# Expert row lists from one-hot products, with gathers and scatters inside the chunk loop of a mixture-of-experts stage

### What does this kernel compute?

```python
x = x + gnn0(layernorm(x), edge_attr, edge_index)         # x1, 1250 x 512
h = layernorm(x)                                          # h1
probs = softmax(h @ router_w.T)                           # 8 experts
weights, chosen = top_k(probs, 2)
weights = weights / (sum(weights) + 1e-9)
for each node and each of its two experts e:              # 2500 picks
    o = relu(h @ w1[e].T + b1[e]) @ w2[e].T + b2[e]       # 512 -> 256 -> 512
x = x + sum over the two picks of weights * o             # x2
x = x + gnn1(layernorm(x), edge_index)                    # x3
x = x + ffn1(layernorm(x))
```

### What was edited?

The fill, the early scatters and the plain token load and store go. Each normed tile is stored twice in plain order to `picked_rows` (row = 125 + pick x 1250 + node). VectorE makes, for each tile and pick, one row of zeros and a one for each node from its rank modulo 128 and one from its expert and its rank divided by 128, the second times the row number; TensorE multiplies the two, and the sum over all picks is a table of 128 partitions by 96 columns whose element is the row that belongs in that place (0 where none does). GpSimd copies three columns of it for each chunk and gathers 128 rows with each; the results are scattered with the same numbers to `expert_rows`, and unused places go to spare rows behind it. Behind the loop SyncE reads both picks of each tile back in plain order. The computation of the pick weights moves behind the loop on VectorE. The diff, cut to its core:

```diff
@@ -45,8 +45,11 @@
...
-EXPERT_ROWS = -(-NODES // CHUNK) * CHUNK
-SLOT_ROWS = (EXPERTS + 1) * EXPERT_ROWS
+PARTS = -(-NODES // CHUNK)
+COLUMNS = EXPERTS * PARTS * SUB
+SPARE_COLUMNS = COLUMNS + PARTS * SUB
+PICKS = 2 * TILES
+PICK_ROWS = TP * (1 + PICKS)
@@ -74,9 +77,11 @@
...
+        jobs += [("index", g) for g, (_, _, at) in enumerate(GROUPS) if at + 1 == t]
         if t >= LAG:
             jobs.append(("h1_T", t - LAG))
-    jobs += [("router", len(GROUPS) - 1), ("rank", len(GROUPS) - 1)]
+    last = len(GROUPS) - 1
+    jobs += [("router", last), ("index", last - 1), ("rank", last), ("index", last)]
@@ -401,13 +420,13 @@
...
-            def rows(self):
+            def column(self):
...
+                eng.reg_mul(self.more, self.more, PARTS)
                 eng.reg_add(self.more, self.more, self.part)
-                return eng.snap(eng.snap(self.more, min_val=0, max_val=SLOT_ROWS // CHUNK - 1) * CHUNK)
+                return eng.snap(eng.snap(self.more, min_val=0, max_val=SPARE_COLUMNS // SUB - 1) * SUB)
@@ -520,8 +539,17 @@
...
-            sp.dma_start(slots.rearrange("(p r) (h d) -> p (r h) d", p=P, h=2), zeros[:, :].bitcast(F32).unsqueeze(1)
-                         .broadcast_to([P, 2 * SLOT_ROWS // P, D // 2])).then_inc(cleared, 16)
+            sp.dma_start(picked_rows[0:TP, :].rearrange("p (h d) -> p h d", h=2), zeros[0:TP, :].bitcast(F32).unsqueeze(1)
+                         .broadcast_to([TP, 2, D // 2])).then_inc(dummy_set, 16)
+
+            def by_pick(rows):
+                return rows[TP:PICK_ROWS, :].rearrange("(k t p) d -> t p k d", k=2, t=TILES)
+
+            for t in range(TILES):
+                sp.wait_ge(h1_ready, t + 1)
+                for at, to in ((0, MAIN), (MAIN, TP)):
+                    sp.dma_start(by_pick(picked_rows)[t, at:to, :, :], H[at:to, t, :].unsqueeze(1).broadcast_to([to - at, 2, D]))\
+                      .then_inc(h1_stored, 16)
             emptied(sp, ("update", TILES - 1))
@@ -529,38 +557,28 @@
...
-            def load_tokens(s, chunk):
-                sp.dma_start(tok[s], slots[bass.ds(chunk.rows(), CHUNK), :].rearrange("(p r) d -> p r d", p=P))\
-                  .then_inc(tok_in[s], 16)
-
             n_rounds = chunk_rounds(sp)
...
             with sp.Fori(0, n_rounds) as i:
                 for s in range(2):
                     expert = ahead.weights()
-                    sp.wait_ge(tok_T[s], i * KT + KT)
-                    load_tokens(s, ahead)
                     sp.wait_ge(moe_copied[s], i * 3 + (3 + s))
                     load_weights(s, expert)
                     ahead.advance()
-                    sp.dma_start(slots[bass.ds(done.rows(), CHUNK), :].rearrange("(p r) d -> p r d", p=P), moe_o[s])\
-                      .then_inc(moe_stored[s], 16)
-                    done.advance()
             for s in range(2):
-                sp.wait_ge(moe_stored[s], n_rounds * 16 + 16)
-                sp.wait_ge(tok_in[s], n_rounds * 16 + 16)
+                sp.wait_ge(moe_stored[s], n_rounds * (16 * SUB))
+            sp.sem_inc(moe_landed, 1)
+            for s in range(2):
+                sp.wait_ge(tok_in[s], n_rounds * (16 * SUB) + 16 * SUB)
                 sp.wait_ge(moe_in[s], n_rounds * 48 + 48)
             sp.wait_ge(moe_drained, 1)
-            sp.sem_inc(moe_landed, 1)
+            for t in range(TILES):
+                for at, to in ((0, MAIN), (MAIN, TP)):
+                    sp.dma_start(back[t][at:to, :, :], by_pick(expert_rows)[t, at:to, :, :]).then_inc(gathered[t], 16)
@@ -645,44 +665,55 @@
...
-            def scatter(t):
-
-                for k in range(2):
-                    pl.indirect_dma_start(slots[:, :], bass.IndirectOffsetOnAxis(ap=place_of[k][:, t:t + 1], axis=0),
-                                          H[:, t, :], None).then_inc(scattered, 16)
-
-            waiting = []
+            pl.wait_ge(split_lo, 2 * TILES)
+            pl.wait_ge(split_used, 2 * TILES)
+            pl.iota(iota_row, pattern=[[1, P]], base=0, channel_multiplier=0,
+                    allow_small_or_imprecise_dtypes=True).then_inc(consts, 1)
+            pl.iota(no_row, pattern=[[1, SPARE_COLUMNS]], base=PICK_ROWS, channel_multiplier=0,
+                    allow_small_or_imprecise_dtypes=True).then_inc(consts, 1)
             for t in range(TILES):
                 inv_std("update", t)
-                if waiting:
-                    scatter(waiting.pop(0))
                 scale_and_shift("x1", t)
-                for g, (ts, _, at) in enumerate(GROUPS):
-                    if at == t + 1:
-                        if g == 0:
-                            pl.wait_ge(cleared, 16)
-                        pl.wait_ge(placed, g + 1)
-                        waiting += ts
-                if waiting:
-                    scatter(waiting.pop(0))
-            for t in waiting:
-                scatter(t)
-            for g, (ts, _, at) in enumerate(GROUPS):
-                if at > TILES:
-                    pl.wait_ge(placed, g + 1)
-                    for t in ts:
-                        scatter(t)
             emptied(pl, ("update", TILES - 1))
             pl.wait_ge(pool, 6)
             pl.tensor_scalar(eyeps, ident[0:TP, 0:TP], eps1, None, ALU.mult).then_inc(pool, 1)
-            pl.wait_ge(moe_landed, 1)
+
+            def take_list(to, table, chunk, count):
+
+                pl.tensor_copy(to, table[:, bass.ds(chunk.column(), SUB)]).then_inc(listed, 1)
+                chunk.advance()
+                pl.wait_ge(listed, count)
+                pl.sem_inc(passed, 1)
+
+            def gather(s, chunk, count):
+
+                take_list(fetch_list[s], row_index, chunk, count)
+                for r in range(SUB):
+                    pl.indirect_dma_start(tok[s][:, r, :], None, picked_rows[:, :],
+                                          bass.IndirectOffsetOnAxis(ap=fetch_list[s][:, r:r + 1], axis=0)).then_inc(tok_in[s], 16)
+
+            n_rounds = chunk_rounds(pl)
+            ahead, done = Chunk(pl, "ahead"), Chunk(pl, "done")
+            pl.wait_ge(dummy_set, 16)
+            pl.wait_ge(h1_stored, 32 * TILES)
+            pl.wait_ge(index_ready, 1)
+            gather(0, ahead, 1)
+            gather(1, ahead, 2)
+            pl.wait_ge(index_ready, 2)
+            with pl.Fori(0, n_rounds) as i:
+                for s in range(2):
+                    pl.wait_ge(tok_T[s], i * KT + KT)
+                    gather(s, ahead, i * 4 + (3 + 2 * s))
+                    for r in range(SUB):
+                        n = SUB * s + r
+                        pl.wait_ge(moe_copied[n % 2], i * 3 + (n // 2 + 2))
+                        if r == 0:
+                            take_list(store_list[s], store_index, done, i * 4 + (4 + 2 * s))
+                        else:
+                            pl.sem_inc(passed, 1)
+                        pl.indirect_dma_start(expert_rows[:, :], bass.IndirectOffsetOnAxis(ap=store_list[s][:, r:r + 1], axis=0),
+                                              moe_o[s][:, r, :], None).then_inc(moe_stored[s], 16)
             for t in range(TILES):
-                if t >= 2:
-                    scale_and_shift("x2", t - 2)
-                for k in range(2):
-                    pl.indirect_dma_start(back[t][k], None, slots[:, :],
-                                          bass.IndirectOffsetOnAxis(ap=place_of[k][:, t:t + 1], axis=0)).then_inc(gathered[t], 16)
-            for t in range(TILES - 2, TILES):
                 scale_and_shift("x2", t)
@@ -1080,18 +1111,37 @@
...
-                for k in range(2):
-                    ins = nc.vector.scalar_tensor_tensor(out=place_of[k][:, these], in0=top_f[:, these, k], scalar=float(EXPERT_ROWS),
-                                                         in1=rank_of[k][:, these], op0=ALU.mult, op1=ALU.add)
-                    if k == 0:
+                block, column, row = rank_block[:, :, these], rank_column[:, :, these], rank_row[:, :, these]
+                chain(nc.vector.tensor_scalar(block, ranks_of[:, :, these], 1.0 / P, 0.5 / P - 0.5, ALU.mult, ALU.add))
+                chain(nc.vector.tensor_scalar(block, block, TO_INT, TO_INT, ALU.add, ALU.subtract))
+                did(nc.vector.scalar_tensor_tensor(out=column, in0=top_f[:, these, :].rearrange("p t k -> p k t"),
+                                                   scalar=float(PARTS * SUB), in1=block, op0=ALU.mult, op1=ALU.add))
+                chain(nc.vector.scalar_tensor_tensor(out=row, in0=block, scalar=-float(P), in1=ranks_of[:, :, these],
+                                                     op0=ALU.mult, op1=ALU.add))
+                for j, (k, t) in enumerate((k, t) for k in range(2) for t in ts):
+                    did(nc.vector.tensor_scalar(row_hot[g % 2][j], iota_row, rank_row[:, k, t:t + 1], None, ALU.is_equal))
+                    ins = nc.vector.tensor_scalar(column_hot[g % 2][j], iota_row[:, 0:COLUMNS], rank_column[:, k, t:t + 1],
```

(127 more changed lines are left out.)

### What did one profiled run look like?

How to read it: one execution, slowest core, us unless ns; L and a number is a source line. 1 busy time by engine, 2 the same in 40 slices (tenths; PEclk the granted TensorE clock), 3 DMA queues, 4 the chain that set the end, 5 groups by cost and what they waited for, 6 DMA issues and landing times.

```text
span 923.1 us, 14660 instructions
## 1 busy us (share of the span) xinstructions
PE 738.9 (80%) x5060; PEld 457.8 (50%) x5060; DVE 485.3 (53%) x1421; ACT 192.8 (21%) x358; POOL 198.2 (21%) x223
## 2 busy tenths in 40 slices
PE   1388989989859799973499970669999999799864
PEld 1255556555548583442355540448755455455431
DVE  6298989988794117773133332555033202340988
ACT  5022221111122001221000000122233312343113
POOL 3001000000016002257000004554000000120698
PEclk9999999999998899875599995679999999989788
DMA  9899989999979997025657774234420000400003
GB/s 226 303 365 362 360 334 387 378 347 365 340 265 337 367 349 262 1 68 153 220 160 248 248 248 125 85 84 175 159 115 1 0 1 0 180 6 1 0 0 112
DMA packets 61538, 178.55 MB, mean 193 GB/s; under 512 B 9537, under 2 KB 37185, under 8 KB 50200
## 3 DMA queue, kind: packets, MB, share of 16 engines
q1 hardware_dynamic: 52504, 167.30, 50.8%
q0 software_dynamic: 8960, 10.29, 4.2%
HBM read 135.25 MB, written 42.28 MB: 192 GB/s over the span
## 4 chain that ended last, share of the span: by engine, by line
PE 59%; DMA 18%; DVE 9%; POOL 6%; issue 4%; ACT 2%; SPq 1%; DVEq 0%; POOLq 0%; ACTq 0%
PE psum L1286 15%; DMA X<-in_edge_attr 12%; PE psum L1407 9%; PE psum L1337 6%; PE psum L1530 5%; PE psum L1541 4%; DVE late L1234 4%; PE psum L1586 4%; PE psum L1488 4%; PE psum L1326 3%; DMA HT<-slots,W 3%; POOL slots L651 3%; PE psum L1342 2%; POOL ln_rs L626 2%; PE psum L1520 1%
## 5 line engine op out<-in xcount | busy, mean ns | idle before, releaser
L1337 PE MATMUL psum<-X 128*32 128x128 f32 x1728 | 60.4, 282 | 41.7 <-DMA X<-in_edge_attr 31.5
L626 POOL TENSOR_TENSOR ln_rs<-ln_ve,small 125x1 f32<-125x1 f32 x60 | 45.0, 750 | 226.1 <-DVE ln_ve L893 224.3
L1407 PE MATMUL psum<-AT,hi 125*128 125x500 f32 (+1 forms) x240 | 61.1, 394 | 36.6 <-ACT hi L738 35.1
L958 DVE TENSOR_SCALAR spare<-U,X 128x200 bf16<-128x200 f32 x328 | 83.5, 319 | 0.0
L1337 PEld LDWEIGHTS psum<-X 128*32 128x32 f32 x1728 | 46.0, 112 | 62.9 <-DMA X<-in_edge_attr 41.6
L1407 PE MATMUL psum<-AT,lo 125*128 125x500 f32 (+1 forms) x240 | 59.6, 389 | 15.5 <-DVE lo L1021 15.5
L1407 PEld LDWEIGHTS psum<-AT,hi 125*128 125x128 f32 x240 | 45.2, 216 | 47.3 <-ACT hi L738 31.6
L1286 PE MATMUL psum<-HT,W 128*128 128x417 f32 (+1 forms) x192 | 67.3, 512 | 0.0
L730 ACT ACTIVATE X<-psum 128x128 f32<-128x128 f32 x81 | 22.4, 277 | 196.7 <-PE psum L1337 196.7
L1286 PE MATMUL psum<-HT,late 128*128 128x417 f32 (+1 forms) x144 | 57.2, 553 | 3.2 <-DVE late L1234 2.3
L1407 PEld LDWEIGHTS psum<-AT,lo 125*128 125x128 f32 x240 | 44.5, 212 | 24.7 <-DVE lo L1021 17.5
(11 more groups left out here) (238 smaller groups left out, 1219.2 us busy)
## 6 DMA issues: line engine op xcount, KB each, us to landing
X<-in_edge_attr SPq DMA_DIRECT2D x54, 1024.0 KB, 6.6
spare<-in_edge_attr SPq DMA_DIRECT2D x27, 1024.0 KB, 6.7
slots<-zeros SPq DMA_DIRECT2D x1, 27648.0 KB, 90.6
spare<-slots SPq DMA_DIRECT2D x10, 768.0 KB, 6.1
slots<-U SPq DMA_DIRECT2D x8, 768.0 KB, 6.7
W<-in_moe_w SPq DMA_DIRECT2D x10, 512.0 KB, 6.2
W<-in_w SPq DMA_DIRECT2D x2, 2048.0 KB, 11.2
late<-in_tv_w SPq DMA_DIRECT2D x1, 4096.0 KB, 15.1
```

What stands on the lines that cost most here:

```text
L626: pl.tensor_tensor(o, v, minus_half[0:v.shape[0], :], ALU.pow).then_inc(inv_std_ready, 1)
L958: nc.vector.tensor_scalar(key_hot[s][:, j, :], iota_key, keys[s][:, j:j + 1], None, ALU.is_equal)
L1337: mm = nc.tensor.matmul(psum[s][HOT * f:HOT * (f + 1), 0:P], dst_hot[s][:, j, :], edge_rows[s][:, j * D + f * P:j * D + (f + 1) * P], star ...
L1407: mm = nc.tensor.matmul(b[:, 0:w], part[0:TP, n % (2 * GROUP), f * P:(f + 1) * P], AT3[:, s, c:c + w], start=opens, stop=False, skip_group ...
```

### What were the times without the change?

| | before |
|---|---|
| time, median of 3 runs | 926.51 us (922.68 to 929.71) |
| time of the profiled execution | 924.88 us |
| its span | 923.1 us |
| PE busy | 738.9 us, 80% |
| DVE busy | 485.3 us, 53% |
| POOL busy | 198.2 us, 21% |
| ACT busy | 192.8 us, 21% |
| chain that ended last | PE 59%, DMA 18%, DVE 9%, POOL 6% |
| fill of `slots` with zeros | one DMA of 27648 KB, 90.6 us to landing |
| token load and chunk store | 768 KB each, median 6.1 and 6.7 us to landing |

### What happened to the run time?

The edit saved 3.0% of the run time.

The changed kernel took 900.65 us (median of 4 runs, 893.48 to 903.94) against 928.11 us of the kernel before beside it (4 runs); the ratio is 0.9702, 95% interval 0.9659 to 0.9745, so 28 us faster. The profiled execution took 901.4 us with a span of 899.6 us, 23.5 us less than the trace of before.

The account below looks back on a forecast made before the run. GpSimd's scatters were taken to bound the stage before the loop, TensorE the loop, and GpSimd's gather order the part behind it. Sum: 926.5 - 11 + 3 - 20 - 1 = 897.5 us; predicted 897, between 880 and 915.

Parts of the forecast that it names:

- one of 11 us: Ahead of the chunk loop: without the early scatters, the loop's first transposes come at about 438 us, 11 us gained.
- the largest: Behind the loop: plain reads of both picks let VectorE run at about 3.1 us a tile, 20 us gained.
- the slips of 3 us: In the loop: about 11 us of GpSimd work roughly fits each 11.6 us chunk; 3 us charged in all.
- 1 us on the last store: Behind the loop: one us more gained, coming from the last store.
- 57 us: Behind the loop, before the change: 57 us hold 25.8 us of VectorE work, as GpSimd's order ties gathers to norms.
- the 36 us: Behind the loop, after the change: tiles at about 3.1 us on VectorE, with the landing and the tail, 36 us.
- The scatters' price on VectorE: Ahead of the loop: taking the 20 scatters out of the chain that VectorE waits in saves about 9 us.
- The lists were charged with 3 us: Ahead of the loop: one-hot products add some 0.3 us of VectorE for each of 20 picks, partly in idle time.
- the forecast had 17 us: Ahead of the loop, 421 to 438 us: lists and registers 6 us, three gathers at 1.5, landing 5.5.
- The strongest counter-case: In the loop: gathers and scatters take 2.5 us, not 1.5; chunks 17 us, 941 us total; slower by over 1% 0.04.

### Why was the prediction right, and which steps of it missed?

The forecast was 897 us with a range of 880 to 915; the kernel took 900.65. The sign and the size were right, and so was the mechanism that brought the gain. The terms of the sum were not: one of 11 us came to nothing, the largest was too small by 7, and the slips of 3 us did not come. That the total was off by so little is in part luck, since these errors, and the 4.5 us that the end of the kernel took more, go in opposite directions.

**Main cause, behind the loop.** The kernel is faster because the way from the chunk loop to layer 1's first products became 28.3 us shorter (83.7 to 55.4 us). The rest of the trace gives 4.8 us back, which leaves the 23.5 us by which the two spans differ. The forecast had named the mechanism and put 20 us on it and 1 us on the last store. Before, GpSimd gathered two rows for each node by an indirect DMA; the gather landed in some 5.7 us, and the next pair of tiles was issued only when the norm of a tile two back was through VectorE and GpSimd, so that a pair of tiles cost 11.7 us. Four kernels part this into its two halves. Time from the loop's last products to the first identity products of layer 1:

| | tied to the norm two tiles back | not held by it |
|---|---|---|
| indirect gathers on GpSimd | 83.7 us (before) | 68.7 us (norms moved four tiles back) |
| plain reads on SyncE | 64.6 us (tie put into the changed kernel) | 55.4 us (after) |

Untying alone gives 15.0 us, plain reads alone 19.1, both 28.3: less than the sum of the two, since each shortens what the other hides. With indirect gathers and no tie, GpSimd is the limit at 4.31 us for a tile: two gathers of 1.27 and 1.67, the power and the shift. With plain reads and no tie it is VectorE at 2.98 us. The medians go the same way: 925.5 us before, 912.2 with the norms moved, 907.7 with plain reads tied, 900.65 with both.

The landing bears on both. Where the chain waited for it, a plain read landed in 3.6 to 3.9 us, a gather in 5.2 to 6.5 us. The Trainium skill, "DMA: Bandwidth & Descriptors", section "Issuing engine by pattern", gives simple loads to SyncE and says of that path that it "is generally faster"; the trace agrees. The same page, section "Anatomy of one DMA — SWDGE (gpsimd) path", fits 2.0 us plus bytes over 436 GB/s for a DMA issued by GpSimd, an estimate of 2.6 us for 125 rows of 2 KB; the gathers here had medians of 4.0 us for the first of a tile and 5.6 for the second, and the measurement decides.

**What the 20 us left out.** The stretch that they were taken from ended too early. The forecast set 57 us, from 560 to 617 us of the trace of before, against 36 (a difference of 21, which it wrote as 20), as if the split at 616.4 us were the last one. It is that of the eighth of ten tiles; the last tile's begins at 621.9. From the issue of the first gather to the split of the last tile it took 62.4 us before (559.4 to 621.9), and from the issue of the first read 35.6 after (559.0 to 594.6). So the 36 us were right and the 57 too few: this part gave 26.8 us. The start of the first read came 0.7 us closer to the loop, where 1 was forecast. It now waits for a load of weights that no chunk uses (551.1 to 558.4 us); the last scatter had landed at about 557 us, an estimate from SyncE's last issue at 551.4 and the 5.5 us that it waited for the scatters. The last 0.7 us are TensorE's, which needed 5.4 us behind the last tile's split before and needs 4.7 after. Before, TensorE got its inputs in bursts and ran each burst after idle time at a lower clock (six products in 2.46 us where they take 1.31 later; granted clock 0.70 over this part, 0.80 after), but it caught up while it waited for the next tiles.

**The step that failed, ahead of the loop.** The forecast had the loop start 11 us earlier without the 20 early scatters. It started as late as before: 105.8 us behind the first update product then, 108.4 now. Three terms were mis-sized.

- The scatters' price on VectorE was put at 9 us, because the chain from 391.3 to 407.6 us was read as one tile. It is two: another update of X stands at 399.0. With the scatters gone and few lists made, three tiles went from 22.6 to 18.5 us, so the price was about 4.
- The lists were charged with 3 us. With 16 of the 20 pairs left out the loop started 7.7 us earlier (8.9 with the landing of the first chunk's last gather set equal), and with every pair and product made twice 18.0 us later. Two compares are 0.44 us of VectorE for each pair (0.3 in the forecast), but the products of a group wait for its last row pair, take 2.0 to 2.9 us at half clock in three of the four groups (granted clock 0.50 between 418 and 450 us), and the next group's work on VectorE waits for them. The forecast counted VectorE's share and neither the products nor the turns that the engines take.
- From the last ranks to the first transposes the forecast had 17 us. It took 18.7 from the last one-hot rows on, since the last gather of the first chunk landed in 7.4 us and not in 5.5.

With 4 us for 9, some 10 for 3 (an estimate for 20 pairs from the 7.7 to 8.9 of 16) and 2 more for the landing, the 11 us are gone.

**The loop.** The forecast feared up to 3 us of slips, since 11 us of GpSimd had to fit in 11.6. None came: the loop's stretch is 94.0 us in both. An indirect DMA in the loop was about 0.97 us instead of the 1.2 that the sum used, which leaves GpSimd 3.3 us of waits in each 11.65 us. The Trainium skill, "Perfetto Trace Analysis", section "DMA Instruction — SWDGE (GPSIMD)", says that such a record ends when the descriptors are written and not when the data are moved; the trace agrees: records of about 1 us, landings of 2.7 to 7.9, half of them over 5.

**The strongest counter-case** was that the indirect DMAs would slow the loop to 17 us for a chunk, through VectorE's work beside them and padding rows on one address. The loop's chunks took 11.6 us, also in the kernel in which most of the rows were padding.

**Given back.** The last part of the kernel, unchanged, took 4.5 us more (295.8 to 300.3). 1.7 us are in the first of two runs of 96 products, which took 33.8 us and now 35.5 us at a granted clock of 0.95 where it was 1.00; about 2.2 us follow up to 810 us, at 0.88 where it was 0.93. The kernels with 68.7 us behind the loop and with 16 pairs left out show 300 us there as well, the one with plain reads tied 298. That the clock fell because TensorE had been busy more evenly ahead of it was not tried and stays open.

**The fill, put at nothing.** The stretch up to the first update product became 2.4 us shorter. Up to the load of X, which stands ahead of everything that was changed, after is 2.7 us later (273.4 and 276.1 us). From there to the first update product it took 70.4 us before and 65.3 after. The kernel with the norms moved back, which also fills 27 MB with zeros, took 70.5; the other three, without that fill, took 64.2 to 64.5. 3.5 us of the difference are one idle stretch of TensorE, in both kernels with the fill, while the fill kept the DMA engines full (their share is 1.06 between 300 and 340 us where after has 0.01). So some 5 us go with the fill, for which the forecast had no term. No kernel changed the fill alone, and how it would hold TensorE is not shown.

### What carries over to other kernels?

When gathered rows come back in an order that is known (each node's own), scatter the results into that order on the way out and read them by plain loads from a queue that does nothing else: the landing leaves the chain, and the consumer sets the pace. If a gather must stay on GpSimd, look at what stands ahead of it in that engine's order; moving the norms two tiles further back alone was worth 15 us of that stretch here, and 13 of the median time. A stretch that is to be priced has to end where the last tile is done, and not at the last row that looks like it. And price a table made on the device by its turns between engines (compare, product, add, next group), not by the busy time of one of them: 8 to 9 us here for 16 pairs that hold 7 us of VectorE.

### What did the runs show of the hardware?

- Indirect DMAs with 128 rows took GpSimd about 0.97 us each in the loop, while most of those with 125 rows before took 1.19 to 1.27. In the kernel with norms moved further back, the five gathers that ran beside VectorE's adds to X took 1.67 to 1.74. Why was not tried.
- Gathers in which most of 128 rows read one address, and scatters in which most write one, landed within 3.2 to 8.7 us and changed nothing in the pace of the loop.
- Six products of layer 1 took 2.46 us behind 3 to 5 us of idle TensorE and 1.31 us in a steady stream. It cost little here, since TensorE was waiting for its inputs in any case: from the split of the last tile to the end of this part it took 5.4 us before and 4.7 after.
- With a fill of 27 MB on the DMA engines, TensorE stood idle for 3.5 us between two runs of products of layer 0, in both kernels that have this fill and in none of the four without it. The fill alone was not tried.
